# The first layer of blocks 0 and 1 by weight group, of blocks 2 and 3 beside attention, with its gate product and residual sum on GpSimd

### Which function is being tuned?

```
x = L0_attn_x                                    # (8, 2048, 1024)
# first layer ("a0" in the kernel)
q, k, v = split(x @ W_qkv.T + b_qkv)             # 1024 columns each
g = sigmoid(x @ W_gate.T + b_gate)
x = layernorm(x + q * cumsum(k * v, axis=1) * g)
# then two layers, and a layernorm of (input of the two layers + their output)
def layer(x):
    q, k, v = split(shift_token(x) @ wqkv)       # 8 heads of 64
    q, k = l2norm, scale, rotary                 # then attention over a window of 512
    x = x + local_attention(q, k, v) @ wo
    h = layernorm(shift_token(x)) * lg + lb
    a, g = split(h @ w1 + b1)                    # 2730 columns each
    return x + (a * gelu(g)) @ w2 + b2
```

### What was edited?

Five things change together. (1) The order: the first layer of blocks 0 and 1 is done group by group of weights, in the order (block, group) 0,0 1,0 0,1 1,1 0,2 0,3 1,2 0,4 0,5 1,3 0,6 0,7, and the last groups of block 1 go beside the norm and the q/k/v products of block 0; blocks 2 and 3 are spread over attention of blocks 0 and 1 and the q/k/v products; the norm of block 3 is done beside the first feed-forward product, and "hn" of block 0 beside attention of block 1. (2) The gate product T2 = T1 * GS and the sum with x go from DVE to GpSimd, which also issues the weight transfers. (3) The temporaries KV, CS, E, T1 and T2 get tiles of their own, and the sum of block 1 goes to HN in place of SB. (4) The first transfers are cut: the G weights of group 0, then x of block 0 in two halves, then K and V, then Q; x of block 1 is loaded ahead of weight groups 1 to 7. (5) Before the first attention the first layer uses three PSUM banks in place of two.

```diff
-def a0_pieces(b):
-    return [("a0", b, m, x) for m in range(DJ) for x in "GKVQ"]
+def a0_pieces(b, m0=0, m1=DJ):
+    return [("a0", b, m, x) for m in range(m0, m1) for x in "GKVQ"]
...
-    o += a0_pieces(0) + ln_stats("A", 0)
-    o += weave(a0_pieces(1), lap[0] + qkv_pieces(0)) + ln_stats("A", 1)
-    o += weave(a0_pieces(2), lap[1] + attn_pieces(0) + wo[0] + qkv_pieces(1)) + ln_stats("A", 2)
-    o += lap[2] + attn_pieces(1, a0_pieces(3)) + ln_stats("A", 3)
-    o += lap[3] + ln_stats("F", 0) + hn[0]
+    for b, m in ((0, 0), (1, 0), (0, 1), (1, 1), (0, 2), (0, 3), (1, 2), (0, 4), (0, 5), (1, 3),
+                 (0, 6), (0, 7)):
+        o += a0_pieces(b, m, m + 1)
+    o += weave(a0_pieces(1, 4, 5), ln_stats("A", 0))
+    o += weave(a0_pieces(1, 5, 7), lap[0], 0.0, 0.7)
+    o += weave(qkv_pieces(0), a0_pieces(1, 7) + a0_pieces(2, 0, 1)) + ln_stats("A", 1)
+    o += attn_pieces(0, weave(a0_pieces(2, 1), lap[1], 0.1, 0.6))
+    o += ln_stats("A", 2) + wo[0]
+    q = qkv_pieces(1)
+    o += weave(q, weave(a0_pieces(3, 0, 2), lap[2], 0.0, 0.4)) + ln_stats("F", 0)
+    o += attn_pieces(1, weave(a0_pieces(3, 2), hn[0], 0.5, 0.9))
...
-        o += weave(w1_pieces(n), side, 0.0, 0.5)
+        if n == 0:
+            o += weave(w1_pieces(n), side + ln_stats("A", 3) + lap[3], 0.0, 0.9)
+        else:
+            o += weave(w1_pieces(n), side, 0.0, 0.5)
...
+            if k == "a0":
+                self.AI.setdefault(p[1:3], len(self.AI))
...
-                elif k == "w1" or (k == "wo" and p[1]):
+                elif k == "w1" or (k == "wo" and p[1]) or not attn:
                     r = banks[0]
                 else:
                     r = next(x for x in banks if x != 2)
...
-        f = self.HN[:].bitcast(F32)
-        self.KV, self.CS, self.E = f[:, 0:512], f[:, 512:1024], f[:, 1024:1536]
-        self.T1, self.T2 = self.HN[:, 3072:3584], self.HN[:, 3584:4096]
+        self.KV = self.sb("KV", BT, F32)[:]
+        self.CS = self.sb("CS", BT, F32)[:]
+        self.E = self.sb("E", BT, F32)[:]
+        self.T1, self.T2 = self.sb("T1", BT)[:], self.sb("T2", BT)[:]
...
+    def asum(self, b):
+        return self.HN if b == 1 else self.SB
...
     # DVE, at "Q":
                 e.scalar_tensor_tensor(self.T1, self.ring[self.RB[p]],
                                        self.VEC[:, C_Q + m:C_Q + m + 1], self.CS,
                                        op0=OP.add, op1=OP.mult).then_inc(S["t1"], 1)
-                e.wait_ge(S["t1"], i + 1)
-                e.wait_ge(S["gate"], i + 1)
-                if i:
-                    e.wait_ge(S["s_sum"], i)
-                e.tensor_tensor(self.T2, self.T1, self.GS, op=OP.mult).then_inc(S["gated"], 1)
-                e.wait_ge(S["gated"], i + 1)
-                if b:
-                    e.wait_ge(S["l_ap"], self.NAP["lap", b - 1, m // 2])
-                e.tensor_tensor(self.SB[:, BT * m:BT * (m + 1)], self.T2, self.x(m, b),
-                                op=OP.add).then_inc(S["s_sum"], 1)
...
     # GpSimd:
-        x_load(0)
-        for m in range(8):
-            e.dma_start(out=self.WA[:, 4096 * m:4096 * (m + 1)],
-                        in_=self.dwa[m]).then_inc(S[f"wa_in{m}"], 16)
+        wa_load(0, 2048, 3072, "wa_in0")
+        for j0, sem in ((0, "x_in0"), (4, "x_in0b")):
+            e.dma_start(out=self.xj(j0, j0 + 4, 0),
+                        in_=self.dx[0][:, BT * j0:BT * (j0 + 4)].rearrange(
+                            "p (j n) -> p j n", j=4)).then_inc(S[sem], 16)
+        wa_load(0, 0, 2048, "wa_kv0")
+        wa_load(0, 3072, 4096, "wa_q0")
         x_load(1)
+        for m in range(1, 8):
+            wa_load(m, 0, 4096, f"wa_in{m}")
         wqkv_load(0)
         x_load(2)
         x_load(3)
...
-            if k == "a0" and p[1] == NB - 1 and p[3] == "Q" and p[2] < NSLOT:
-                e.wait_ge(S["filled"], F[p])
-                slot_load(p[2])
+            if k == "a0" and p[3] == "Q":
+                _, b, m, _ = p
+                i = self.AI[b, m]
+                e.wait_ge(S["t1"], i + 1)
+                e.wait_ge(S["gate"], i + 1)
+                if i:
+                    e.wait_ge(S["s_sum"], i)
+                e.tensor_tensor(self.T2, self.T1, self.GS, op=OP.mult).then_inc(S["gated"], 1)
+                e.wait_ge(S["gated"], i + 1)
+                if b > 1:
+                    e.wait_ge(S["l_ap"], self.NAP["lap", 2 * b - 4, m // 2])
+                e.tensor_tensor(self.asum(b)[:, BT * m:BT * (m + 1)], self.T2, self.x(m, b),
+                                op=OP.add).then_inc(S["s_sum"], 1)
+                if b == NB - 1 and m < NSLOT:
+                    e.wait_ge(S["filled"], F[p])
+                    slot_load(m)
```

More of the change, by code:

```diff
@@ L36 @@
 SEM_NAMES = (
-    "const_in", "x_in0", "x_in1", "x_in2", "x_in3", "wqkv_in", "wo_in", "tab_in",
+    "const_in", "x_in0", "x_in0b", "wa_kv0", "wa_q0", "x_in1", "x_in2", "x_in3", "wqkv_in", "wo_in", "tab_in",
     "slot_in0", "slot_in1", "slot_in2", "slot_in3", "slot_in4", "prep",
@@ L185, in _number @@
         self.LQ, self.LAP, self.HC, self.NAP = {}, {}, {}, {}
+        self.AI = {}
         filled = sq = lq = ap = halo = 0
+        attn = False
         banks = [0, 1, 2]
@@ L189, in _number @@
             k = p[0]
+            attn = attn or k == "sc"
+            if k == "a0":
+                self.AI.setdefault(p[1:3], len(self.AI))
             if k in ("a0", "v", "wo", "w1", "tp") or (k == "w2" and p[3] == 0):
@@ L338, in kt @@
         return self.KT[:, o + lo:o + hi]
+    def asum(self, b):
+        return self.HN if b == 1 else self.SB
     def lsrc(self, kind, i, j):
         if kind == "A":
-            return self.SB[:, BT * j:BT * (j + 1)]
+            return self.asum(i)[:, BT * j:BT * (j + 1)]
         if kind == "F":
@@ L367, in pe @@
                 _, b, m, x = p
-                i = 8 * b + m
+                i = self.AI[b, m]
                 if m == 0 and x == "G":
@@ L372, in pe @@
                     e.wait_ge(S[f"wa_in{m}"], 16)
+                if b == 0 and m == 0 and x in "KQ":
+                    e.wait_ge(S["wa_kv0" if x == "K" else "wa_q0"], 16)
                 w0 = 4096 * m + 1024 * "KVGQ".index(x)
                 for j in range(DJ):
+                    if b == 0 and m == 0 and x == "G" and j == 4:
+                        e.wait_ge(S["x_in0b"], 16)
                     ins = e.matmul(bank, self.WA[:, w0 + 128 * j:w0 + 128 * (j + 1)], self.x(j, b),
@@ L585, in act @@
             if k == "a0" and p[3] == "K":
-                i = 8 * p[1] + p[2]
+                i = self.AI[p[1], p[2]]
                 e.wait_ge(S["filled"], F[p])
@@ L612, in act @@
                 if kind == "A":
-                    e.wait_ge(S["s_sum"], 8 * i + j + 1)
+                    e.wait_ge(S["s_sum"], self.AI[i, j] + 1)
                 elif kind == "F":
@@ L732, in dve @@
                 if b:
-                    e.wait_ge(S["carry"], i - 7)
+                    e.wait_ge(S["carry"], self.AI[b - 1, m] + 1)
                 e.tensor_tensor_scan(self.CS, self.CST[:, 1:2].broadcast_to((128, BT)), self.KV,
@@ L779, in dve @@
                     e.wait_ge(S["l_ap"], a - 1)
-                e.tensor_tensor(tmp, self.SB[:].rearrange("p (j n) -> p j n", j=DJ)[:, 2 * jp:2 * jp + 2, :],
+                e.tensor_tensor(tmp, self.asum(b)[:].rearrange("p (j n) -> p j n", j=DJ)[:, 2 * jp:2 * jp + 2, :],
                                 self.R[:].unsqueeze(1).broadcast_to((128, 2, BT)),
@@ L798, in dve @@
                 if n == 0:
-                    e.wait_ge(S["s_sum"], 32)
+                    e.wait_ge(S["l_ap"], self.NAP["lap", 1, 3])
                 else:
@@ L981, in slot_load, with wa_load @@
                             in_=self.dw2[l, q - 11]).then_inc(sem, 16)
-        x_load(0)
-        for m in range(8):
-            e.dma_start(out=self.WA[:, 4096 * m:4096 * (m + 1)],
-                        in_=self.dwa[m]).then_inc(S[f"wa_in{m}"], 16)
+        def wa_load(m, lo, hi, sem):
+            e.dma_start(out=self.WA[:, 4096 * m + lo:4096 * m + hi],
+                        in_=self.dwa[m][:, lo:hi]).then_inc(S[sem], 16)
+        wa_load(0, 2048, 3072, "wa_in0")
[5 more added lines that the diff above has]
+        wa_load(0, 3072, 4096, "wa_q0")
         x_load(1)
+        for m in range(1, 8):
+            wa_load(m, 0, 4096, f"wa_in{m}")
         wqkv_load(0)
```

### What does the profiler show before the change?

How to read it: one execution, slowest core, us unless ns; L and a number is a source line. 1 busy time by engine, 2 the same in 40 slices (tenths; PEclk the granted TensorE clock), 3 DMA queues, 4 the chain that set the end, 5 groups by cost and what they waited for, 6 DMA issues and landing times.

```text
span 2057.9 us, 30816 instructions; the slowest of 8 cores (2047.0 to 2057.9 us)
## 1 busy us (share of the span) xinstructions
PE 1725.3 (84%) x9874; PEld 795.7 (39%) x10064; DVE 984.8 (48%) x1771; ACT 778.4 (38%) x1431; POOL 93.2 (5%) x176
## 2 busy tenths in 40 slices
PE   5887569587599789879988998899889878989895
PEld 2333223244244444344433443444344334434341
DVE  2546444566424752474256326732673367333413
ACT  2444243355314541453144234613453246322311
POOL 1000000000000000000000000000000000001000
PEclk9999689799799999999999999999999999999998
DMA  9910000041174456385645653465257724578971
GB/s 160 168 36 11 21 1 1 31 70 34 34 120 70 80 91 121 59 140 104 118 75 96 114 107 74 83 115 94 53 89 111 146 37 79 103 157 137 175 139 55
DMA packets 39865, 180.54 MB, mean 88 GB/s; under 512 B 4128, under 2 KB 12576, under 8 KB 26912
## 3 DMA queue, kind: packets, MB, share of 16 engines
q0 software_dynamic: 28352, 157.30, 45.2%
q1 hardware_dynamic: 11360, 21.26, 3.1%
HBM read 323.25 MB, written 12.58 MB: 163 GB/s over the span
## 4 chain that ended last, share of the span: by engine, by line
PE 63%; DVE 18%; issue 8%; ACT 7%; DMA 2%; DVEq 1%; ACTq 0%; another core or an unknown queue 0%; POOL 0%; SPq 0%; POOLq 0%
PE pR L552 28%; PE pR L571 11%; PE pR L375 8%; DVE NM L858 3%; PE pS L422 3%; PE pR L538 3%; ACT P L674 3%; PE pR L503 2%; PE pR L453 2%; DMA outT<-SB 1%; PE pS L392 1%; DVE RBT L841 1%; DVE ZN L824 1%; PE pS L394 1%; PE pS L491 1%
## 5 line engine op out<-in xcount | busy, mean ns | idle before, releaser
L552 PE MATMUL pR<-HN,WA 128*128 128x512 bf16 (+1 forms) x2700 | 620.0, 385 | 41.8 <-DVE WA L922 24.9
L552 PEld LDWEIGHTS pR<-HN,WA 128*128 128x128 bf16 (+1 forms) x2752 | 273.6, 100 | 374.6 <-issue 64.4
L571 PE MATMUL pR<-WA 128*128 128x512 bf16 (+1 forms) x1339 | 334.7, 383 | 6.6 <-issue 3.7
L922 DVE SCALAR_TENSOR_TENSOR WA<-pR,VEC,GT 128x512 bf16<-128x512 f32 (+1 forms) x176 | 132.0, 750 | 422.5 <-PE pR L552 368.8
L699 ACT ACTIVATE GT<-pR,VEC 128x512 bf16<-128x512 f32 (+1 forms) x176 | 120.9, 687 | 521.9 <-PE pR L552 521.8
L375 PE MATMUL pR<-XT,WA 128*128 128x512 bf16 x989 | 259.2, 409 | 32.4 <-DMA WA<-wa 21.6
L674 ACT ACTIVATE P<-pS,NM 128x640 bf16<-128x640 f32 (+4 forms) x256 | 183.9, 723 | 214.2 <-DVE NM L858 205.3
L858 DVE TENSOR_REDUCE NM<-pS 128x1 f32<-128x640 f32 (+4 forms) x256 | 177.5, 735 | 40.4 <-PE pS L491 39.4
L571 PEld LDWEIGHTS pR<-WA 128*128 128x128 bf16 (+1 forms) x1408 | 128.6, 98 | 164.1 <-issue 43.0
L503 PE MATMUL pR<-EYE,P 128*128 128x128 bf16 x1120 | 107.5, 223 | 86.4 <-DVE PT L880 72.9
L375 PEld LDWEIGHTS pR<-XT,WA 128*128 128x128 bf16 x1024 | 101.2, 103 | 161.8 <-issue 69.9
(11 more groups left out here) (82 smaller groups left out, 1484.8 us busy)
## 6 DMA issues: line engine op xcount, KB each, us to landing
WA<-w_i POOLq DMA_DIRECT2D x80, 1024.0 KB, 8.8
WA<-w_i POOLq DMA_DIRECT2D x64, 704.0 KB, 7.1
WA<-wa POOLq DMA_DIRECT2D x8, 1024.0 KB, 38.8
outT<-SB SPq DMA_DIRECT2D x32, 256.0 KB, 6.4
WQKV<-wqkv_i POOLq DMA_DIRECT2D x6, 1024.0 KB, 46.5
WA<-w_i POOLq DMA_DIRECT2D x8, 768.0 KB, 7.9
XT<-xT POOLq DMA_DIRECT2D x4, 1024.0 KB, 76.7
TAB<-rope SPq DMA_DIRECT2D x8, 512.0 KB, 3.6
```

What stands on the lines that cost most here:

```text
L552: ins = e.matmul(bank[0:wd, :], self.slot(i)[:, w0 + 128 * j:w0 + 128 * j + wd], self.HN[:, BT * j:BT * (j + 1)], start=(j == 0), stop=(j ...
L571: ins = e.matmul(bank, self.slot(i)[0:kk, 128 * pc:128 * (pc + 1)], self.hg(pc)[0:kk, :], start=(pc == 0), stop=(pc == NPC - 1))
L922: e.scalar_tensor_tensor(self.hg(c)[0:wd, :], self.ring[self.RB[p]][0:wd, :], self.vec(n // NB, O_B1A + c)[0:wd, :], self.GT[0:wd, g0:g0 + ...
```

### What were the times without the change?

| | us |
|---|---|
| median of 3 runs | 2064.14 (2062.15 to 2311.62) |
| the profiled execution, time | 2059.47 |
| the profiled execution, span of the slowest core | 2057.9 |
| PE busy in the span | 1725.3 (84%) |
| DVE busy | 984.8 (48%) |
| ACT busy | 778.4 (38%) |
| POOL busy | 93.2 (5%) |
| first matmul of the first layer starts | 21.6 |
| the chain's stretch of the first feed-forward product starts | 551.43 |

### Faster or slower?

The edit saved 2.4% of the run time.

The kernel after takes 2014.39 us (2010.33 to 2223.0, four runs) against 2063.53 us for the kernel before on the same chip: the ratio is 0.9758, with an interval of 0.9743 to 0.9772. That is 49 us or 2.4% faster, about half of what was forecast, and above the upper end of the range by 4 us. The execution of 2223.0 us had four cores at a granted clock of about 0.82, and executions of that kind are left out of every ratio.

What follows compares the result with a forecast made beforehand. TensorE, kept waiting by order in the first 551 us, was taken as the bound: 108 us less 14 kept gives 94; with some attention gaps, about 97 us off 2062 gives 1965 us, range 1928 to 2010.

Steps and rivals of the forecast that it cites:

- What goes is idle time around the norms: Before the first feed-forward product: exposed norms of blocks 0, 2 and 3 (with the feed-forward's) go, filled by first-layer products.
- 81 us of idle time: TensorE's idle time in five stretches before the first feed-forward product: 12.8, 21.0, 14.5, 15.0 and 18.1 us.
- 27 us of lost clock: In the same five stretches, TensorE's busy time ran at clock 0.64 to 0.87, costing about 27 us against full clock.
- five stretches of 40 us: Stretches around the norms and in attention, within the first 551 us, where TensorE is not fully busy.
- 14 us: Kept back from 108 us: about 10 for remaining norms and block 1's input wait, about 4 for block 3's statistics.
- first-layer products stand in those places: At the exposed norms, 80 to 120, 360 to 400 and 520 to 560 us, first-layer products were to fill TensorE.
- at the start, which the forecast had put at nothing: At the kernel's start, the earlier first matmul gives back only what the wait on block 1's input takes.
- The norms that the forecast names: Block 0's (80 to 120 us), block 2's (360 to 400) and block 3's with the feed-forward's (520 to 560).
- The step on DVE's pace: In first-layer groups: DVE loses 0.85 us a group, 27 us in all, but none sets a 7 us group's pace.
- 10 us for norms and for the wait on the input of block 1: Kept back: about 10 us for norms still ending ahead of each attention and block 1's input wait at the start.
- The norm of block 3 in the first feed-forward step: About 4 us kept back for block 3's statistics, whose matmuls now lie in the feed-forward.
- The rival, a GpSimd pair too slow to hide: First-layer groups: a 10.5 us pair, 3.5 over each of 32 groups, returns 112 us: about 2077 us; no separate chance.

### Why the prediction had the sign right and the size twice too large

The main cause of the measured outcome: the new order takes away most of TensorE's waits for norms, 54.4 us before and 16.9 us after on the core that was followed; with the old order alone put back they are 55.6 us. The forecast wanted twice as much, because it also counted on the idle time inside attention and on nearly all of the lost clock. In attention TensorE waits for softmax steps, 57.9 us before and 53.2 us after, with first-layer steps ahead of them in the in-order queues of DVE and ACT. The time went from 2063.5 to 2014.4 us (ratio 0.9758, interval 0.9743 to 0.9772), where 1965 us was forecast.

- **"What goes is idle time around the norms" was right, and it is the larger part of the gain.** With only the old order put back, all else of the change kept, the kernel took 2051 to 2071 us, a ratio to before of 0.9988 (0.9958 to 1.0018). But the profiled execution of these had a granted clock of 0.78 from 28 to 200 us, where the kernel before had 0.96; cores with a mean clock of 0.948 to 0.952 took 2039 us, against 2055 us in the kernel before. So, as an estimate, about 33 of the 49 us are the order's, and about 16 us come from the rest of the change. The two long waits at the head of attention (11.7 and 9.7 us), behind the norm of the block ahead in DVE's queue, disappeared.

- **The step that failed: the forecast added up 81 us of idle time and 27 us of lost clock in five stretches of 40 us and let all of it go but 14 us, because "first-layer products stand in those places".** With the 14 us taken off the idle time, that asks for 67 us of idle time and 27 us of clock. Up to the first feed-forward product there came 44 us of idle time (157.7 to 114.1 us), of which 9.5 us came at the start, which the forecast had put at nothing, and about 6.5 us of clock. The norms that the forecast names lie in three of the five stretches. The other two (200 to 240 and 280 to 320 us), with 35.5 of the 81 us and 10 of the 27 us, lay in attention of block 0, where first-layer products of block 2 stood already; of their idle time 11.7 us were behind a norm and went, and most of the rest was for softmax results. The three stretches alone, less the 14 us, come to about 49 us, which is the measured gain, but by luck, for it is made up of other items.

- **What the runs showed in its place: the softmax waits of the two attentions stayed, 57.9 us before and 53.2 us after.** The number of first-layer matmuls is fixed, and those beside the two attentions were 408 before and 416 after, so there was hardly anything more to fill these waits with. Where attention of block 0 got 72 more, its softmax waits fell from 35.2 to 22.7 us; where attention of block 1 lost 64 (and got 9 us of DVE's steps for the feed-forward's norm), they rose from 22.7 to 30.5 us.

- **Why they are so long is shown by what shortens them.** With 7 of 8 first-layer matmuls of blocks 2 and 3 left out, 97 us of TensorE's work, the first feed-forward product started only 28 us earlier, and attention of block 1 still took 103.2 us in place of 112.0; part of that is the lower clock that came with it (0.51 and 0.54 in the attentions). With all matmuls kept and only the DVE and ACT steps of these products cut to an eighth of their columns, it started 38 us earlier, at 453.5 us in place of 491.6, and the softmax waits fell from 53.2 to 28.1 us. Cut on DVE alone it started 24 us earlier, on ACT alone 12 us. The timeline shows the way it works: exponentials done at 419.9 us, the reciprocal that follows only at 423.9 us, since DVE first waits for and then works on a first-layer group; TensorE stands 2.3 us for it.

- **The step on DVE's pace held in one place only.** The forecast said of the 0.85 us a group that DVE loses that "none of it sets the pace of a 7 us group". Where first-layer groups stood alone, no DVE step set the pace: 28.6 to 104.6 us had TensorE busy for all 76.0 us. Beside attention DVE was busy for 74.4 of the 112.0 us of attention of block 1, ACT for 57.7 us, and a queue that is two thirds busy still delays what stands behind a wait.

- **The clock.** Of 27 us of lost clock in these stretches nearly all was to come back. The granted clock in attention of block 0 did rise from 0.77 to 0.91, in attention of block 1 it fell from 0.91 to 0.88. All of TensorE's busy time ahead of the feed-forward fell by 12 us, and 5.5 us of that are statistics matmuls that moved behind its start.

- **Norms that remain.** The forecast kept 10 us for norms and for the wait on the input of block 1. The norms' stages alone still hold 20.7 us: TensorE waits for the squares of the sums of block 0 (3.9 us once), and for each norm's end ahead of the first scores (4.1 and 4.2 us). The norm of block 3 in the first feed-forward step was put at 4 us; that step grew from 205.4 to 208.7 us.

- **The rival, a GpSimd pair too slow to hide, did not come.** The two steps take 1.22 us each, 2.4 us a group of 7 us. Putting them back on DVE gave 2022.6 us, and the feed-forward started 9 us later. What GpSimd gives is not busy time of DVE: in attention of block 1 DVE is busy for 74.4 us with GpSimd's help and 74.1 us in the 116.6 us without it. The 5.1 us that left DVE (6 groups of 0.85 us) are taken up again, 3.0 us of them by the slower scaling of the probabilities. Nor is it much idle time of TensorE (115.5 us up to the feed-forward with the pair on DVE, 114.1 us with it on GpSimd): TensorE's matmuls took 8.8 us more, at a granted clock of 0.90 in place of 0.92. What makes the clock higher with the pair on GpSimd stays open. The Trainium skill, Perfetto Trace Analysis (Optimizing Scalar/DVE Operations), says that moving operations from DVE to GpSimd may not help as the two share a port; here DVE's busy time agrees with it, and the start of the feed-forward, 9 us earlier, does not.

What stays open: a list order that puts first-layer steps behind the softmax steps in DVE's queue was not tried, so how much of the 53 us can be had with the steps at full width is not known. The rest of the change (GpSimd's part, the transfers, the third bank) was not tried piece by piece under the old order.

### What carries over to other kernels?

Before counting idle time as something that more matmuls will fill, look at whether independent matmuls stand there already and whether any are left to put there; the row of waits names what the idle time is for. When two chains of work are woven on TensorE, weave them for every in-order engine that serves both: a step that waits for the one chain stops the other behind it, at a busy share of two thirds. What a step moved to GpSimd gives cannot be read from DVE's busy time; it takes the waits and the granted clock of each stage. And before a run is called equal to another, compare their granted clocks stretch by stretch: a lower clock can hide a gain.

### What did the runs show of the hardware?

- GpSimd slows some DVE steps and not others. The scaling of 128x640 bf16 probabilities took 383 ns without GpSimd's elementwise steps and 476 ns beside them in attention of block 1; over the whole run its longest instance went from 390 to 1278 ns, and a GpSimd step takes 1221 ns. The row minimum out of PSUM took 817 and 816 ns. The Trainium skill, SBUF — State Buffer (Who interferes with whom), states that a `tensor_scalar` in a 2-port mode and a GpSimd instruction exclude each other for the whole instruction, and that `tensor_reduce` never contends; both agree with these numbers, though no run shows in which mode the scaling ran.
- A product of two 128x512 bf16 tiles took 1221 ns on GpSimd and 426 ns on DVE, 2.9 times as long. The Trainium skill, GPSIMD Engine Reference (4.1 Engine selection), has about 2 times for operations of two inputs; the measurement stands for this shape and type.
- The granted clock fell to 0.51 and 0.54, close to the lower level of 1.2 GHz, in the attentions from which 7 of 8 first-layer matmuls had been left out, where TensorE was busy for 43.9 of 88.5 us and 60.0 of 103.2 us; with them in place it was 0.91 and 0.88, with 76.1 of 100.3 us and 81.4 of 112.0 us busy.
